# Starting the feed-forward inside attention's tail, and layer-norm operands in PSUM

## The chip, the cores and the metric

The kernel runs on one core of a Trainium2 chip. The metric is the device time in microseconds of one execution of the whole program. The core's engines are TensorE (PE; its weight loads are the row PEld), VectorE (DVE), ScalarE (ACT), GpSimd (POOL) and SyncE (SP), which issues most DMA transfers. Each engine runs its own list of instructions in the written order; semaphores order the engines among each other.

## The reference, cut to what matters

One layer on 16 sequences of 256 tokens with 512 features: a state-space kernel makes the tokens, latent attention with a rotary part follows, then a feed-forward of width 2048.

```python
h = tok_ref(x, log_dt, log_w_real, w_imag, 512)            # [16, 256, 512]
n = layernorm(h)
q = n @ Wq                                                 # 16 heads, 32 nope + 64 rope
c_kv = n @ Wdkv; k_nope, v = split(c_kv @ Wukv); k_rope = n @ Wkr
scores = (q_nope . k_nope + rope(q_rope) . rope(k_rope)) / sqrt(96), causal
h = h + (softmax(scores) @ v) @ Wo
n = layernorm(h)
out = h + gelu(n @ proj1.T + b1) @ proj2.T + b2
```

## The kernel before

The program has three blocks one after the other, with a join of all engines between them: the token mixer, attention and the feed-forward. All matrix products except scores and probabilities are made of three float32r products of a high and a low part: ScalarE or GpSimd rounds a value to its high part ("hi"), VectorE or GpSimd subtracts to get the low part ("lo").

**Attention** works batch by batch (16 batches, b = 0 to 15) in stages whose order is written out by hand. `FILL` gives for each step of a batch the stages that are put between the head stages, with the batch they belong to relative to the current one. `attention_order` adds the head stages: at step s REC of head s-3, S of head s-1, EXP of head s-2, then the fill, then PV and PT. Every engine goes through the same list and does its own part of each stage. The names that matter: S makes scores of a head (TensorE) and their maxima (VectorE, L894); EXP the exponentials (ScalarE); REC the reciprocals (VectorE, L899) and the scaling (GpSimd, L721); PT transposes the probabilities (TensorE, L1002), copied out by ScalarE for the heads in `PT_ACT` and by VectorE for the others (L903; head 3 is VectorE's); PV of four heads (L1011) waits for the fourth head's copy, and its result becomes o_hi (ScalarE) and o_lo (VectorE, L906). WO is the output projection and its sum with h on VectorE (L888). XT and X2T transpose the normed tokens (L955) of the first and the second norm. QR makes rope parts of q, which VectorE multiplies (L849, L850), GpSimd adds (`add_rope`, L708) and SP scatters.

A layer norm has three stages: LNS or LN2S (`statistics` on VectorE), LNR or LN2R (`guess` on ScalarE), LNN or LN2N (`newton_step`, five operations on 128x2 elements on VectorE, L829 to L837, and `normalise` on GpSimd, L702). The second norm of the batch before, LN2N, stands at step 8, right behind QR 3 and in front of PT of head 2; steps 9 and 10 hold XT 0 and 1 of the next batch, and PV 0 comes at the end of step 10:

```python
    8: [("QR", 0, 3), ("LN2N", -1, 0)],
    9: [("XT", 1, 0)],
    10: [("XT", 1, 1)],
```

The last batch's tail, with nothing beside it, is PV 3, WO, LN2S, LN2R, LN2N, X2T; SP then stores x2, the normed and transposed tokens, and waits for it to land (L693) before the block ends.

**The feed-forward** runs over 8 chunks (c) of 512 tokens and 16 inner tiles (m) of 128 hidden features. `up(c, m)` is 12 products of 128x512 into one of two banks, ScalarE applies Gelu (L1139) and rounds, VectorE subtracts (L1150), and `down(c, m)` is 12 products into four banks. Before the first chunk SP loads x (L1082) and raw weights of each tile into a ring of three; GpSimd splits each tile's up and down weights (L1117 hi, L1119 lo), 32 splits in all; ScalarE loads tile 0's weights itself and rounds x (L1134), VectorE makes x_lo (L1103).

Of the kernel before, what the change touches and what calls it, by code (L numbers as in the profile page):

```python
# [503 lines left out]

PT_ACT = (0, 1, 2, 4, 8, 9, 12, 13, 14, 15)
# [56 lines left out]
def attention(nc, mixed, whi, wlo, ident, rope_tok, rope_feat, causal, h2_dram, x2_dram):  # L562

    with ExitStack() as ctx:
# [39 lines left out]
        x2_t = sb("x2_t", [P, KD, SEQ])  # L604

        shared = [bank(f"shared{i}", [P, 512]) for i in range(2)]
        s_bank = [bank(f"s_bank{i}", [P, 3 * P]) for i in range(2)]
        pt_bank = [bank(f"pt_bank{i}", [P, 3 * P]) for i in range(2)]
        pv_bank = bank("pv_bank", [P, SEQ])

# [19 lines left out]
        h2_ready, x2_ready, h2_stored, x2_stored = map(sem, ("h2_ready", "x2_ready", "h2_stored", "x2_stored"))  # L630
# [28 lines left out]
        def _(sp):  # L659
# [9 lines left out]
            for stage, b, n, bank_use in batches():  # L669
                if stage == "QR":  # L670
                    wait(sp, q_rope_ready, b, 4, n + 1)
                    wait(sp, done["S"], b, HEADS, 4 * n + 4 - HEADS)
                    for j in range(4):
                        for i in range(2):
                            sp.dma_start(q_t[32 * i:32 * i + 32, 4 * n + j, :],
                                         q_cos[32 * j:32 * j + 32, n % 2, i, :]).then_inc(q_rope_in[4 * n + j], 16)
                if stage == "QN":
# [15 lines left out]
            sp.wait_ge(x2_stored, 16 * BATCH)  # L693

        @block.gpsimd
        def _(pool):
            def normalise(j, b):
# [3 lines left out]
                for t in range(TT):  # L701
                    pool.tensor_scalar(xn[j][:, t, :], h_sb[:, b % 3, t, :], lnt[j][:, 4, t:t + 1],  # L702
                                       lnt[j][:, 5, t:t + 1], ALU.mult, ALU.add).then_inc(xn_ready[j], 1)
# [6 lines left out]
            for stage, b, n, bank_use in batches():  # L710
# [6 lines left out]
                if stage == "REC":  # L717
# [5 lines left out]
                    ins.then_inc(norm_ready, 1)  # L723
                if stage == "KRX":
# [10 lines left out]
        def _(act):  # L735
# [9 lines left out]
            for stage, b, n, bank_use in batches():  # L745
# [55 lines left out]
                if stage == "PV":  # L801
                    wait(act, done["PV"], b, 4, n + 1)
                    wait(act, done["WO"], b, 2, 0)
                    act.activation(o_hi[:, n, :], pv_bank[:], ACT.Copy).then_inc(o_hi_ready, 1)


        @block.vector
        def _(dve):
# [43 lines left out]
            for stage, b, n, bank_use in batches():  # L852
# [51 lines left out]
                if stage == "PV":  # L904
                    wait(dve, o_hi_ready, b, 4, n + 1)
                    dve.tensor_tensor(o_lo[:, n, :], pv_bank[:], o_hi[:, n, :].bitcast(F32),  # L906
                                      ALU.subtract).then_inc(o_lo_ready, 1)


        @block.tensor  # L910
        def _(pe):
# [28 lines left out]
            for stage, b, n, bank_use in batches():  # L940
# [72 lines left out]
                if stage in done:  # L1013
                    last.then_inc(done[stage], 1)

def feed_forward(nc, x2_dram, h2_dram, w_up, w_down, bias_up, bias_down, out):

    with ExitStack() as ctx:  # L1020
# [6 lines left out]
        def sem(name):  # L1027
            return ctx.enter_context(nc.semaphore(name))

        CH = 512  # L1030
        NC = TOKENS // CH
        NT = CH // P
        NM = HIDDEN // P
        RAW = 3
        G = 3
        up_hi = sb("up_hi", [P, NM, KD, P], F32R)
        up_lo = sb("up_lo", [P, NM, KD, P], F32R)
        down_hi = sb("down_hi", [P, NM, DIM], F32R)
        down_lo = sb("down_lo", [P, NM, DIM], F32R)
        raw = sb("raw", [P, RAW, 2, DIM])  # L1040
        b1 = sb("b1", [P, NM])
        b2 = sb("b2", [P, DIM])
        x_raw = sb("x_raw", [P, KD, CH])
        x_hi = sb("x_hi", [P, KD, CH], F32R)
        x_lo = sb("x_lo", [P, KD, CH], F32R)
        g_raw = sb("g_raw", [P, 2, CH])
        g_hi = sb("g_hi", [P, G, CH], F32R)
        g_lo = sb("g_lo", [P, G, CH], F32R)
        res = sb("res", [P, NT, DIM])
        up_bank = [bank(f"up_bank{i}", [P, CH]) for i in range(2)]  # L1050
        out_bank = [bank(f"out_bank{i}", [P, DIM]) for i in range(NT)]

        raw_in = [[sem(f"raw_{part}_in{i}") for part in ("up", "down")] for i in range(RAW)]
        x_in = [sem(f"x_in{k}") for k in range(KD)]
        bias_in, res_in, w_ready, w_half = map(sem, ("bias_in", "res_in", "w_ready", "w_half"))
        x_hi_ready, x_lo_ready, up_done, gelu_done, g_hi_ready, g_lo_ready = map(
            sem, ("x_hi_ready", "x_lo_ready", "up_done", "gelu_done", "g_hi_ready", "g_lo_ready"))
# [5 lines left out]
        def _(sp):  # L1063
            def load_x(c):
                sp.wait_ge(x_lo_ready, c * KD)
                sp.sem_inc(gate_sp, 1)
                for k in range(KD):
                    sp.dma_start(x_raw[:, k, :], x2_dram[:, k, bass.ds(c * CH, CH)]).then_inc(x_in[k], 16)
# [12 lines left out]
            for k in range(KD):  # L1081
                sp.dma_start(x_raw[:, k, :], x2_dram[:, k, 0:CH]).then_inc(x_in[k], 16)  # L1082
            for m in range(1, NM):
                if m >= RAW:
                    sp.wait_ge(w_ready, 2 * (m - RAW) + 2)
                sp.dma_start(raw[:, m % RAW, 0, :], w_up[:, m, :]).then_inc(raw_in[m % RAW][0], 16)
# [174 lines left out]
```

## Time and profile before

| what | value |
|---|---|
| median of 3 runs | 1792.87 us (1788.56 to 1793.14) |
| the profiled execution | 1789.97 us |
| its span | 1788.2 us |
| TensorE busy | 1654.3 us, 93% |
| VectorE busy | 812.5 us, 45% |
| ScalarE busy | 761.9 us, 43% |
| GpSimd busy | 661.1 us, 37% |
| mean granted clock of TensorE | 0.976 of full speed |
| attention, about | 216 to 1056 us of the span |
| feed-forward | 1059.85 us to the end |

The times of the profile count from the start of the span, and a busy time is the sum of an engine's instructions. The granted clock of a stretch is the mean of TensorE's two levels, 2.4 GHz (1.00) and 1.2 GHz (0.50). A time in brackets behind a row of the timeline is the engine's idle time just before it, with what ended it; "issue" means that the profile shows no releaser.

### The profile page before, as it was taken

The page shows a single profiled execution, that of the slowest core. Times are in us where ns is not written, and L with a number is a line of the kernel's source. Part 1 is how long each engine was busy: PE and PEld are TensorE (multiplying, and loading weights), DVE is VectorE, ACT ScalarE, POOL GpSimd, SP SyncE. Part 2 cuts the span into 40 slices and gives each one's busy share as a digit, 9 for nine tenths or more (in the row PEclk, how much of TensorE's full clock was granted, in tenths as well). Part 3 has the DMA queues.
Part 4 walks back from the last instruction along what each step waited for, and adds up shares of the span by engine and source line. Part 5 has one row for each costly group of instructions (what it writes and reads, how often), then busy time and mean ns, then how long its engine had stood idle before and what let it go on. Part 6 is the DMA issues. An engine that isn't in the chain of part 4 may idle for free. (4 is left out here: it accounts for less than half of the span.)

```text
span 1788.2 us, 32933 instructions
## 1 busy us (share of the span) xinstructions
PE 1654.3 (93%) x11552; PEld 1431.1 (80%) x11552; DVE 812.5 (45%) x2378; ACT 761.9 (43%) x2054; POOL 661.1 (37%) x895
## 2 busy tenths in 40 slices
PE   1888799999999999999999959999999999999998
PEld 1888688888988888888888847888888888888886
DVE  8995456666555766655666532211111111111111
ACT  5762255555555555455555542323232323232321
POOL 2885344545444544444544439511111111111110
PEclk9999799999999999999999979999999999999999
DMA  1342211222221222221222133210101010101000
GB/s 53 113 145 101 69 45 51 61 65 60 66 57 51 64 63 63 63 59 49 66 63 70 46 116 119 76 65 10 60 14 56 18 52 22 48 23 47 23 23 24
DMA packets 101409, 104.69 MB, mean 59 GB/s; under 512 B 17056, under 2 KB 75296, under 8 KB 101280
## 3 DMA queue, kind: packets, MB, share of 16 engines
q1 hardware_dynamic: 83712, 89.40, 16.2%
q10 hardware_dynamic: 17568, 13.63, 2.6%
q8 instruction: 73, 1.20, 0.3%
q14 instruction: 56, 0.46, 0.1%
HBM read 44.24 MB, written 33.55 MB: 44 GB/s over the span
## 5 line engine op out<-in xcount | busy, mean ns | idle before, releaser
L1150 DVE TENSOR_TENSOR g_lo<-g_raw,g_hi 128x512 fp32r<-128x512 f32 x128 | 100.3, 783 | 543.5 <-ACT g_hi L1142 543.5
L1139 ACT ACTIVATE g_raw<-up_bank,b 128x512 f32<-128x512 f32 x128 | 88.0, 687 | 498.1 <-PE up_bank L1170 498.1
L916 PE MATMUL shared<-xt_hi,whi 128*128 128x256 f32 x896 | 278.8, 311 | 1.8 <-DVE xt_lo L866 1.5
L721 POOL TENSOR_SCALAR probs<-probs,recips 128x128 f32<-128x128 f32 (+1 forms) x512 | 210.1, 424 | 186.6 <-DVE recips L899 186.5
L794 ACT ACTIVATE probs<-probs,neg_max 128x128 f32<-128x128 f32 (+1 forms) x512 | 227.4, 447 | 108.9 <-DVE neg_max L894 108.0
L918 PE MATMUL shared<-xt_hi,wlo 128*128 128x256 f32 x896 | 250.8, 280 | 0.0
L917 PE MATMUL shared<-xt_lo,whi 128*128 128x256 f32 x896 | 250.4, 280 | 0.0
L1168 PE MATMUL up_bank<-x_hi,up_hi 128*128 128x512 f32 x512 | 201.6, 394 | 12.2 <-POOL up_lo L1119 11.4
L1170 PE MATMUL up_bank<-x_hi,up_lo 128*128 128x512 f32 x512 | 202.9, 396 | 0.0
L1180 PE MATMUL out_bank<-down_hi,g_hi 128*128 128x512 f32 x512 | 202.6, 396 | 0.0
L1181 PE MATMUL out_bank<-down_lo,g_hi 128*128 128x512 f32 x512 | 202.5, 396 | 0.0
L1182 PE MATMUL out_bank<-down_hi,g_lo 128*128 128x512 f32 x512 | 202.4, 395 | 0.0
L1169 PE MATMUL up_bank<-x_lo,up_hi 128*128 128x512 f32 x512 | 201.2, 393 | 0.0
L1103 POOL TENSOR_TENSOR x_lo<-x_raw,x_hi 128x512 fp32r<-128x512 f32 x28 | 35.3, 1292 | 422.5 <-ACT x_hi L1134 422.5
L916 PEld LDWEIGHTS shared<-xt_hi,whi 128*128 128x128 f32 x896 | 169.6, 189 | 14.3 <-DVE q_sin L850 6.5
L894 DVE CUSTOM_DVE_ANT_0 probs<-s_bank,mask 128x128 f32<-128x128 f32 (+1 forms) x512 | 160.3, 351 | 38.8 <-PE s_bank L994 36.0
L917 PEld LDWEIGHTS shared<-xt_lo,whi 128*128 128x128 f32 x896 | 169.8, 190 | 2.5
L499 PE MATMUL ypsum<-vt,wts 128*64 128x128 f32 x2048 | 121.0, 283 | 53.3 <-DVE wts L457 44.9
L708 POOL TENSOR_TENSOR q_cos<-q_cos,q_sin 128x512 f32<-128x512 f32 x64 | 82.0, 1282 | 238.7 <-DVE q_sin L850 238.7
L918 PEld LDWEIGHTS shared<-xt_hi,wlo 128*128 128x128 f32 x896 | 169.1, 189 | 0.0
L499 PEld LDWEIGHTS ypsum<-vt,wts 128*64 128x64 f32 x2048 | 119.0, 143 | 55.1 <-DVE wts L457 48.6
L994 PE MATMUL s_bank<-k_t,q_t 96*128 96x256 f32 x512 | 159.9, 395 | 0.0
(164 smaller groups left out, 3150.1 us busy)
## 6 DMA issues: line engine op xcount, KB each, us to landing
q_t<-q_cos SPq DMA_DIRECT2D x512, 32.0 KB, 1.9
mixed<-ystage SPq DMA_DIRECT2D x32, 256.0 KB, 2.4
q_t<-q_nope SPq DMA_DIRECT2D x256, 32.0 KB, 1.8
h_dram<-h_sb SPq DMA_DIRECT2D x16, 512.0 KB, 2.8
x_dram<-x_t SPq DMA_DIRECT2D x16, 512.0 KB, 3.3
x_raw<-x_dram SPq DMA_DIRECT2D x32, 256.0 KB, 5.7
res<-h_dram SPq DMA_DIRECT2D x8, 1024.0 KB, 5.7
out<-res SPq DMA_DIRECT2D x32, 256.0 KB, 2.1
```

The lines of the kernel that those rows point to most:

```text
L499: last = pe.matmul(ypsum[p][rows, e, :], wts[:, b, (r * TT + t) * HE + he, :], v[:, b, t * HE + he, :], start=s == 0 and r == 0, stop=s == ...
L721: ins = pool.tensor_scalar(probs[:, n % RING, cols], probs[:, n % RING, cols], recips[:, n, t:t + 1], 1.0, ALU.mult, ALU.mult)
L794: ins = act.activation(probs[:, n % RING, cols], probs[:, n % RING, cols], ACT.Exp, bias=neg_max[:, n, t:t + 1], scale=-1.0, accum_out=sum ...
L916: pe.matmul(out, lh, rh, start=first and n == 0, stop=False)
L917: pe.matmul(out, lh, rl, start=False, stop=False)
L918: last = pe.matmul(out, ll, rh, start=False, stop=final and n == len(pairs) - 1)
L1168: pe.matmul(up_bank[m % 2][:], up_hi[:, m, k, :], x_hi[:, k, :], start=k == 0, stop=False)
L1169: pe.matmul(up_bank[m % 2][:], up_hi[:, m, k, :], x_lo[:, k, :], start=False, stop=False)
L1170: last = pe.matmul(up_bank[m % 2][:], up_lo[:, m, k, :], x_hi[:, k, :], start=False, stop=k == KD - 1)
L1180: pe.matmul(out_bank[t][:], g_hi[:, m % G, rows], down_hi[:, m, :], start=m == 0, stop=False)
L1181: pe.matmul(out_bank[t][:], g_hi[:, m % G, rows], down_lo[:, m, :], start=False, stop=False)
L1182: last = pe.matmul(out_bank[t][:], g_lo[:, m % G, rows], down_hi[:, m, :], start=False, stop=m == NM - 1)
```

## The change

- A new class `FeedForward` holds what both blocks need, and is made ahead of attention. Its raw weight ring lies over q's work buffers, its raw x over one slot of h and over `xn0`, its x_hi, x_lo, the first six up and down weight tiles and g over the attention weights `whi` and `wlo` that are no longer used. The two banks for up are the banks for scores.
- SP, at QR 3 of the last batch, waits for q's scatter and loads the raw weights of tiles 0 to 2, x of chunk 0 and the biases: twelve transfers.
- GpSimd, behind REC of the last head, splits up 0, down 0 and up 1. ScalarE rounds x behind PV 3, VectorE subtracts.
- TensorE makes up 0 and up 1 behind the last WO, in front of X2T. The feed-forward's first chunk starts at tile 2, and stands outside the loop on TensorE and ScalarE.
- SP's wait for the store of x2 moves behind the loads of all weights in the feed-forward.
- The norms: mean, variance and the Newton value s lie in a PSUM bank. The first operation is now (var + EPS) * g instead of g * g, the second s * g instead of s * v.

```diff
@@ newton_step @@
-                v, g, s, y, m = (lnt[j][:, k, :] for k in (0, 2, 3, 4, 5))
+                g, y, m = (lnt[j][:, k, :] for k in range(2, 5))
+                mean, var, s = (norm_bank[:, j, k, :] for k in range(3))
-                dve.tensor_tensor(s, g, g, ALU.mult).then_inc(newton[j], 1)
+                dve.scalar_tensor_tensor(out=s, in0=var, scalar=EPS, in1=g, op0=ALU.add, op1=ALU.mult).then_inc(newton[j], 1)
-                dve.tensor_tensor(s, s, v, ALU.mult).then_inc(newton[j], 1)
+                dve.tensor_tensor(s, s, g, ALU.mult).then_inc(newton[j], 1)
...
-                dve.tensor_tensor(y, g, s, ALU.mult).then_inc(newton[j], 1)
+                dve.tensor_tensor(y, s, g, ALU.mult).then_inc(newton[j], 1)
-                dve.scalar_tensor_tensor(out=m, in0=meanvar[j][:, :, 0], scalar=-1.0, in1=y,
+                dve.scalar_tensor_tensor(out=m, in0=mean, scalar=-1.0, in1=y,
@@ attention: banks @@
+        norm_bank = bank("norm_bank", [P, 2, 3, TT])
+        meanvar = [norm_bank[:, j, 0:2, :].rearrange("q x t -> q t x") for j in range(2)]
@@ attention, SP @@
+                if (stage, b, n) == ("QR", BATCH - 1, 3):
+                    wait(sp, q_rope_ready, b, 4, 4)
+                    for h in range(HEADS):
+                        sp.wait_ge(q_rope_in[h], 32 * BATCH)
+                    for i in range(2):
+                        sp.wait_ge(q_nope_in[i], 128 * BATCH)
+                    for m in range(2):
+                        ffn.load_weights(sp, m)
...
+                    for k in range(KD):
+                        sp.dma_start(ffn.x_raw[k], x2_dram[:, k, 0:CH]).then_inc(ffn.x_in[k], 16)
+                    ffn.load_weights(sp, 2)
...
-            sp.wait_ge(x2_stored, 16 * BATCH)
@@ attention, GpSimd, behind REC @@
+                    if (b, n) == (BATCH - 1, HEADS - 1):
...
+                        ffn.split_weights(pool, 0, 0)
+                        ffn.split_weights(pool, 0, 1)
+                        ffn.split_weights(pool, 1, 0)
@@ attention, ScalarE and VectorE, behind PV @@
+                    if (b, n) == (BATCH - 1, 3):
...
+                        ffn.round_x(act, 0)
...
+                    if (b, n) == (BATCH - 1, 3):
+                        ffn.split_x(dve, 0)
@@ attention, TensorE @@
+                if (stage, b, n) == ("WO", BATCH - 1, 1):
+                    wait(pe, max_ready, b, HEADS, HEADS)
+                    ffn.up_products(pe, 0, 0)
+                    ffn.up_products(pe, 0, 1)
@@ feed-forward, SP @@
+            for m in range(RAW, NM):
+                sp.wait_ge(w_ready, 2 * (m - RAW) + 2)
+                ffn.load_weights(sp, m)
+            sp.wait_ge(ffn.x2_stored, 16 * BATCH)
@@ feed-forward, GpSimd @@
+            ffn.split_weights(pool, 1, 1)
+            for m in range(2, NM):
+                for part in range(2):
+                    ffn.split_weights(pool, m, part)
@@ feed-forward, TensorE @@
+            def chunk(c, first):
                 for m in range(NM):
-                    up(c, m)
+                    if m >= first:
+                        up(c, m)
                     if m >= 2:
                         down(c, m - 2)
...
+            chunk(0, 2)
+            with pe.Fori(1, NC) as c:
+                chunk(c, 0)
```

The new functions on the tail's path are these:

```python
    def split_weights(self, pool, m, part):
        hi, lo = (self.up, self.down)[part][m]
        ...
        pool.wait_ge(self.raw_in[m % RAW][part], 16 * (m // RAW + 1))
        pool.tensor_scalar(hi, self.raw[:, m % RAW, part, :], 1.0, 1.0, ALU.mult, ALU.mult).then_inc(self.w_half, 1)
        pool.wait_ge(self.w_half, 2 * m + part + 1)
        pool.tensor_tensor(lo, self.raw[:, m % RAW, part, :], hi.bitcast(F32), ALU.subtract).then_inc(self.w_ready, 1)

    def up_products(self, pe, c, m):
        bank, (up_hi, up_lo) = self.up_bank[m % 2], self.up[m]
        pe.wait_ge(self.w_ready, 2 * m + 1)
        for k in range(KD):
            if m == 0:
                pe.wait_ge(self.x_lo_ready, c * KD + (k + 1))
            pe.matmul(bank[:], up_hi[:, k, :], self.x_hi[:, k, :], start=k == 0, stop=False)
            pe.matmul(bank[:], up_hi[:, k, :], self.x_lo[:, k, :], start=False, stop=False)
            last = pe.matmul(bank[:], up_lo[:, k, :], self.x_hi[:, k, :], start=False, stop=k == KD - 1)
        last.then_inc(self.up_done, 1)
```

## Rows read from the trace of the kernel before

**Rows 1.** TensorE's waits in the feed-forward: for whom, total us, times, longest.
```profile
PE up_bank L1168 <- POOL up_lo L1119: 11.4, 1, 11.4
PE up_bank L1168 <- ACT g_raw L1139: 0.8, 1, 0.8
```
**Rows 2.** Timeline of TensorE, attention, first and later of fifteen: start, us, idle in brackets.
```profile
280.68 1.51 PE L1011 MATMUL pv_bank<-probs_t,v_sb 128*32 128x256 f32 x16 [2.37 <-issue]
...
602.69 0.86 PE L1011 MATMUL pv_bank<-probs_t,v_sb 128*32 128x256 f32 x16 [2.44 <-issue]
...
1026.48 0.86 PE L1011 MATMUL pv_bank<-probs_t,v_sb 128*32 128x256 f32 x16 [2.50 <-issue]
```
**Rows 3.** Timeline of all engines, 598 to 603 us, ahead of PV 0.
```profile
598.84 0.42 DVE L831 TENSOR_TENSOR lnt<-lnt 128x2 f32<-128x2 f32 x1
...
599.22 1.27 POOL L708 TENSOR_TENSOR q_cos<-q_cos,q_sin 128x512 f32<-128x512 f32 x1
599.29 1.22 DVE L833 TENSOR_SCALAR lnt<-lnt 128x2 f32<-128x2 f32 x1
599.64 0.60 PE L955 MATMUL shared<-ident,xn 128*128 128x128 f32 x4
...
601.43 0.69 DVE L866 TENSOR_TENSOR xt_lo<-shared,xt_hi 128x512 fp32r<-128x512 f32 x1
...
602.04 0.55 DVE L903 COPY probs_t<-pt_bank 128x384 f32<-128x384 f32 x1
```
**Rows 4.** Two Newton lines over the span: duration ns min/median/max.
```profile
L831 DVE TENSOR_TENSOR lnt<-lnt x32: 160/266/1262, 183.7 to 1051.7; 128x2 f32<-128x2 f32 x32
L833 DVE TENSOR_SCALAR lnt<-lnt x32: 169/170/1224, 183.9 to 1051.9; 128x2 f32<-128x2 f32 x32
```
**Rows 5.** The same view, one line with a PSUM operand, one without.
```profile
L906 DVE TENSOR_TENSOR o_lo<-pv_bank,o_hi x64: 424/424/426, 230.8 to 1042.1; 128x256 fp32r<-128x256 f32 x64
L1150 DVE TENSOR_TENSOR g_lo<-g_raw,g_hi x128: 691/693/1759, 1073.7 to 1775.3; 128x512 fp32r<-128x512 f32 x128
```
**Rows 6.** Windows behind two of the fifteen holes: length, busy us, PEclk, DMA share, GB/s.
```profile
549.00:557.00 8.00, 8.00 (x62) 7.16 (x55) 4.58 (x21) 5.78 (x21) 3.70 (x9) 0.79 0.20 59
603.00:611.00 8.00, 7.96 (x82) 6.76 (x75) 5.75 (x27) 5.58 (x22) 4.42 (x11) 1.00 0.29 91
```
**Rows 7.** A window and a timeline row of the last batch's tail.
```profile
1040.00:1044.00 4.00, 2.37 (x24) 1.56 (x23) 0.42 (x1) 1.10 (x3) 0.00 (x0) 1.00 0.02 4
...
1042.68 0.47 PE L916 MATMUL shared<-whi,o_hi 128*128 128x512 f32 x1 [1.05 <-DVE o_lo L906]
```
**Rows 8.** Timeline from the last norm to the third inner tile; SP's wait.
```profile
1053.50 1.94 PE L955 MATMUL shared<-ident,xn 128*128 128x128 f32 x8 [5.08 <-POOL xn L702]
...
1056.10 0.60 SPq L690 DMA_DIRECT2D x_dram<-x_t  x1
...
SPq L693 <- DMA x_dram<-x_t: 2.7, 1, 2.7
...
1059.85 1.78 SPq L1082 DMA_DIRECT2D x_raw<-x_dram  x4
...
1060.97 1.28 ACT L1134 ACT_TABLE_LOAD   x1 [4.90 <-issue]
...
1076.05 0.47 PE L1168 MATMUL up_bank<-x_hi,up_hi 128*128 128x512 f32 x1 [0.78 <-ACT g_raw L1139]
```
**Rows 9.** Windows: the idle time ahead of X2T, and the feed-forward's first products.
```profile
1048.40:1053.40 5.00, 0.02 (x1) 0.00 (x0) 3.21 (x11) 0.41 (x2) 0.81 (x2) 0.87 0.28 105
1066.80:1072.50 5.70, 5.66 (x13) 4.42 (x14) 3.05 (x3) 2.05 (x3) 5.45 (x6) 0.50 0.77 259
```
**Rows 10.** GpSimd's splits (ns min/median/max) and ScalarE's Gelu (us in all, mean ns).
```profile
L1117 POOL TENSOR_SCALAR up_hi<-raw x16: 612/620/1063, 1064.3 to 1128.9; 128x512 fp32r<-128x512 f32 x16
L1119 POOL TENSOR_TENSOR up_lo<-raw,up_hi x16: 1277/1297/1694, 1065.0 to 1129.6; 128x512 fp32r<-128x512 f32 x16
...
L1139 ACT ACTIVATE g_raw<-up_bank,b 128x512 f32<-128x512 f32 x128 | 88.0, 687 | 498.1 <-PE up_bank L1170 498.1
```

More of the change, by code:

```diff
@@ L676, in _ @@
                                          q_cos[32 * j:32 * j + 32, n % 2, i, :]).then_inc(q_rope_in[4 * n + j], 16)
+                if (stage, b, n) == ("QR", BATCH - 1, 3):
[6 more added lines that the diff above has]
+                        ffn.load_weights(sp, m)
+                    wait(sp, done["XT"], b, 2, 2)
+                    sp.wait_ge(x2_stored, 16 * (CH // SEQ))
+                    sp.wait_ge(h2_stored, 16 * (BATCH - 2))
+                    wait(sp, xn_ready[1], BATCH - 3, 2, 2)
+                    for k in range(KD):
+                        sp.dma_start(ffn.x_raw[k], x2_dram[:, k, 0:CH]).then_inc(ffn.x_in[k], 16)
+                    ffn.load_weights(sp, 2)
+                    sp.dma_start(ffn.b1[:], ffn.bias_up).then_inc(ffn.bias_in, 16)
+                    sp.dma_start(ffn.b2[:], ffn.bias_down.rearrange("(a d) -> a d", a=1).to_broadcast([P, DIM])).then_inc(ffn.bias_in, 16)
                 if stage == "QN":
@@ L804, in _ @@
                     act.activation(o_hi[:, n, :], pv_bank[:], ACT.Copy).then_inc(o_hi_ready, 1)
+                    if (b, n) == (BATCH - 1, 3):
+                        wait(act, done["QR"], b, 4, 4)
+                        wait(act, done["QN"], b, 2, 2)
+                        ffn.round_x(act, 0)
         @block.vector
@@ L1028, in sem @@
             return ctx.enter_context(nc.semaphore(name))
-        CH = 512
-        NC = TOKENS // CH
         NT = CH // P
-        NM = HIDDEN // P
-        RAW = 3
         G = 3
[L1036 to L1045, printed above, removed]
+        b1, b2, x_raw, up_bank = ffn.b1, ffn.b2, ffn.x_raw, ffn.up_bank
+        g_hi, g_lo = ffn.g_hi, ffn.g_lo
         g_raw = sb("g_raw", [P, 2, CH])
-        g_hi = sb("g_hi", [P, G, CH], F32R)
-        g_lo = sb("g_lo", [P, G, CH], F32R)
         res = sb("res", [P, NT, DIM])
-        up_bank = [bank(f"up_bank{i}", [P, CH]) for i in range(2)]
-        out_bank = [bank(f"out_bank{i}", [P, DIM]) for i in range(NT)]
[L1053 to L1057, printed above, removed]
+        x_in, bias_in, w_ready, up_done, x_lo_ready = ffn.x_in, ffn.bias_in, ffn.w_ready, ffn.up_done, ffn.x_lo_ready
+        for table, name in ((ffn.up, "up"), (ffn.down, "down")):
+            shape = [P, KD, P] if name == "up" else [P, DIM]
+            for m in range(len(table), NM):
+                table.append((sb(f"{name}_hi{m}", shape, F32R)[:], sb(f"{name}_lo{m}", shape, F32R)[:]))
+        out_bank = [bank(f"out_bank{i}", [P, DIM]) for i in range(NT)]
+        res_in, gelu_done, g_hi_ready, g_lo_ready = map(sem, ("res_in", "gelu_done", "g_hi_ready", "g_lo_ready"))
         down_done, res_biased, out_ready, out_stored, gate_sp = map(
@@ L1122, in _ @@
             with pool.Fori(1, NC) as c:
-                split_x(pool, c)
+                ffn.split_x(pool, c)
                 add_bias(c)
@@ L1127, in _, with gelu @@
         def _(act):
-            act.dma_start(raw[:, 0, 0, :], w_up[:, 0, :]).then_inc(raw_in[0][0], 16)
-            act.dma_start(raw[:, 0, 1, :], w_down[:, 0, :]).then_inc(raw_in[0][1], 16)
-            with act.Fori(0, NC) as c:
-                act.wait_ge(up_done, c * NM)
-                for k in range(KD):
-                    act.wait_ge(x_in[k], c * 16 + 16)
-                    act.activation(x_hi[:, k, :], x_raw[:, k, :], ACT.Copy).then_inc(x_hi_ready, 1)
+            def gelu(c):
                 act.wait_ge(bias_in, 32)
@@ L1163, in up @@
                     pe.wait_ge(gelu_done, c * NM + (m - 1))
-                pe.wait_ge(w_ready, 2 * m + 1)
-                for k in range(KD):
-                    if m == 0:
-                        pe.wait_ge(x_lo_ready, c * KD + (k + 1))
-                    pe.matmul(up_bank[m % 2][:], up_hi[:, m, k, :], x_hi[:, k, :], start=k == 0, stop=False)
-                    pe.matmul(up_bank[m % 2][:], up_hi[:, m, k, :], x_lo[:, k, :], start=False, stop=False)
-                    last = pe.matmul(up_bank[m % 2][:], up_lo[:, m, k, :], x_hi[:, k, :], start=False, stop=k == KD - 1)
-                last.then_inc(up_done, 1)
+                ffn.up_products(pe, c, m)
             def down(c, m):
```

116 lines of the change are left out of this document (72 added, 44 removed).

## The prediction, made before the changed kernel was run

> **What bounds the kernel now.** I read the waits of TensorE first, stretch by stretch, and only then the engines' busy shares. In the feed-forward TensorE waits twice in 728 us, 11.4 and 0.8 us, both in the first 17 us of the block [rows 1]; the rest of that block is matrix products end to end, so an earlier start of its product number 25 is an earlier end. In attention TensorE is the bound too, with one regular hole: the view in order of time shows, once in each of fifteen batches, an idle time of 2.4 us in front of a PV stage [rows 2]. The reader is to see two things: a hole of 2.4 us that comes back every 53 us, and a start of the feed-forward that takes 11 us. Everything else in the diff matters only through these.
>
> What opens the regular hole? The timeline around 602 us tells it [rows 3]. TensorE has issued the second XT stage by 599.64 and is through about 600.25. PV 0 needs the transposed probabilities of head 3, which VectorE copies at 602.04 (L903); PV starts at 602.69, as that copy ends. VectorE has no idle time ahead of it: it runs, in its written order, the five small Newton operations of LN2N (L829 to L837), then REC, the maxima of S, the low part of XT (L866, 601.43), then L903. Two of the five are far too long for 128x2 elements: L831 takes 0.42 us, and L833 1.22 us. GpSimd's L708 runs from 599.22 for 1.27 us, so it ends at 600.49; L833, begun at 599.29, ends at 600.51. Over all 32 norms L831 ranges from 160 to 1262 ns and L833 from 169 to 1224 [rows 4], with the same operands. They wait for GpSimd's instruction. What does not stretch is an operation with one operand in PSUM: L906 took 424 to 426 ns in 64 instances all over attention, while the all-SBUF L1150 ranges from 691 to 1759 [rows 5], the long ones beside GpSimd's splits.
>
> **The change part by part: the norms.** Each of the five operations now has at most one SBUF input, since the mean, the variance and s lie in a PSUM bank; L833's successor reads and writes PSUM only. The number of operations is the same. If they behave as L906 does, LN2N loses (0.42 - 0.16) + (1.22 - 0.17) = 1.31 us of stall. Behind it on VectorE's queue stand REC, S, XT and L903, none of which had idle time, so L903 and PV 0 come 1.31 us sooner, and the hole shrinks from 2.44 to 1.13 us. Could something else be late next? S of that step and the first XT transposes are issued on TensorE before 599.64, so their VectorE parts find data; GpSimd's normalise begins at 600.5 instead of 601.0 and its user X2T comes a step later. I take the whole 1.31. Thirteen of fifteen batches show this pattern, two a single stall worth 1.1: 13 x 1.31 + 2 x 1.05 = 19.1 us. The bounds are 0 (the stall stays) and 15 x 2.44 = 36.6 (the hole closes). The norms at LNN stall by 0.1 us where VectorE then waits for TensorE: nothing. In SBUF-only form the last norm of the tail had no stall: nothing there either.
>
> No row has an operation of this size with its output in PSUM. The nearest with a PSUM input is L866, 0.69 us for 128x512 [rows 3]; all-SBUF L1150 takes 0.693 at the same size when undisturbed [rows 5]: the operand's place costs nothing, and I price it so.
> The Trainium skill (VectorE: DVE Perf Modes, the section on the TRN2 errata) has a rule that speaks against the change: a fixed part of 120 cycles with a PSUM source against 58 with an SBUF source; at its 0.96 GHz that is an estimated 65 ns more an operation, 0.32 us for five, and 15 x 0.32 = 4.8 us of the gain gone, 1752 instead of 1747. Rows 3 and 5 do not agree with it, and I go by them.
>
> **The clock.** After nine of the fifteen holes the granted clock is 0.79 or 0.80 over 8 us, after the other six it stays 1.00; the two rows of [rows 6] are one of each. At half speed a mean of 0.79 loses 0.21 x 8 = 1.68 us, nine times 15.1 us. Will a hole of 1.13 us still do it? In the tail a hole of 1.05 us follows two others of 1.03 and 0.58, in a stretch where TensorE is busy 2.37 of 4 us, and the clock stays 1.00 [rows 7]. I take it that it stays up: 15.1 us, with both ends (0 and 15.1) kept.
>
> **The tail.** Before: TensorE ends WO about 1048.4, sits 5.08 us until the last norm lets X2T begin at 1053.50, the store of x2 is issued at 1056.10, SP waits 2.7 us for it to land, the feed-forward's queues open at 1059.85 (0.45 us of hand-over), and the third inner tile's first product starts at 1076.05 [rows 8]. After:
> - The first two inner tiles (24 products of 128x512) go into the 5.08 us hole. Thirteen took 5.70 us at half clock [rows 9], so 0.22 each at full and 5.3 in all: X2T starts 0.2 to 0.4 us later, and gets that back since its transposes then run at full clock, which had fallen before them (0.87 in 1048.4 to 1053.4 [rows 9]). Net 0, bounds -0.3 and +0.5.
> - Their inputs must be there by 1048.4. GpSimd is idle by 1040 (no instruction in 1040 to 1044 [rows 7]); three splits of 0.62 + 1.30, at worst 1.06 + 1.69 [rows 10], end between 1045.8 and 1048.3, and the second up tile is wanted only at 1051. x: after o_lo at 1042.6, four roundings on ScalarE and four differences on VectorE at 0.69 to 1.76 [rows 5] end between 1046 and 1049.8; about 1047 by the middle. VectorE's h + WO of tile 0 stands behind them, tile 1's at 1048.5 as before. So 0, at worst 1.4 us. SP issues twelve more transfers and waits for q's scatter some 18 us ahead of this; behind it stands only the store of batch 14, for which nobody waits until the end. If that cover were gone the x loads would add their lateness one for one.
> - The wait for the landing of x2 moves past the weight loads: block start 1059.85 - 2.7 = 1057.15.
> - GpSimd then has two splits ahead of the third tile (down 1, up 2), their raw data loaded already: 2 x 1.95 = 3.9 us by the medians, 5.5 at worst [rows 10], plus 0.25 of start and hand-over: 1061.3, at worst 1062.9. ScalarE needs a table load of 1.28 [rows 8] and one Gelu of 0.69 [rows 10] from 1057.15: 1059.2, hidden under it.
> - The third tile starts 1076.05 - 1061.3 = 14.75 us sooner. But before, the first tiles had paid for the half clock (5.70 us at 0.50 [rows 9], a loss of 2.85) and now the third pays: TensorE idles over 6 us from 1055, and it lost its clock within the 5.08 us before X2T. 14.75 - 2.85 = 11.9 us.
> - Afterwards GpSimd makes a tile's two splits in 3.9 to 5.5 us against 24 products in 5.3 to 5.6, so TensorE does not wait. ScalarE's table loads fall from 16 to 15, off the path. Weight tiles in other SBUF places and an unrolled first chunk: no row tells a cost, taken as 0, within 1 us either way.
>
> **Sum**: 19.1 + 15.1 + 11.9 = 46.1 us. The profiled execution took 1789.97 us around a span of 1788.2; it should be 1743.9. The median of the runs, 1792.87, is 2.9 above it: 1746.8, so 1747. Runs of this kernel spread over 0.25%; a change under 0.3% (5.4 us) can't be told from none.
>
> **Rivals.**
> - The clock still falls after the shorter holes. For: it fell after nine alike and not after six alike, so the length is not the whole of it. Against: the tail's 1.05 us. If as often as now, 1792.9 - 31.0 = 1762; if half as often, 1754.
> - The stall stays, because the Newton steps still read or write one SBUF operand, or another queue entry holds PV 0. Against: L906. Only the tail is left: 1792.9 - 11.9 = 1781.
> - The tail gives nothing (x late, or GpSimd slow at the block's start), the norms all: 1792.9 - 34.2 = 1759.
> - Slower: the small operations with PSUM output are slow in themselves. LN2N's chain of five sits on the path fifteen times and takes about 2.3 us today, stalls included; to eat the tail's 11.9 and 5.4 more it must be (11.9 + 5.4)/15 = 1.15 us longer, 3.4 us or 0.65 us for each operation instead of a bare 0.16. From there it decides, and gives 1798. L866 at 0.69 for 512 elements speaks against it.
> - Nothing done: PV 0's hole and the start both keep their length, 1793. The code moves both, so little is left for it.
>
> **How the numbers follow.** Forecast 0.56 (own range 1741 to 1754, from the bounds of GpSimd's splits, x and the small costs), clock falls again 0.18, stall stays 0.10, tail gives nothing 0.06, more closes than I count (under 1741) 0.05, slower 0.03, nothing 0.02. The range 1738 to 1764 leaves out the stall that stays, the last two, and a little below: under 0.2. Faster 0.95, same 0.02, slower 0.03.
>
> **What would show it.** L831 and L833's successors at 0.16 to 0.2 us in every norm while L708 runs; the PV hole near 1.1 us; granted clock 1.00 in the 8 us after every hole; 24 products between 1048 and 1054 on the old scale and X2T right behind; 0.5 us between the x2 store's issue and the block's start; up tile 2 waiting for GpSimd's up_lo, at clock 0.50. The prediction is wrong if the hole keeps 2.4 us with short norms (another releaser), or if TensorE waits in WO or X2T.

## The result: 1738.46 us instead of 1793.01, and the profile after

| | before | after |
|---|---|---|
| median of 4 runs, us | 1793.01 (1788.56 to 1793.65) | 1738.46 (1736.48 to 1739.98) |
| ratio, 95% interval | | 0.970 (0.968 to 0.972) |
| profiled execution, its span, us | 1789.97, 1788.2 | 1736.48, 1734.7 |
| mean granted clock | 0.976 | 0.990 |
| VectorE busy, us | 812.5 | 790.4 |

The change is worth 54.6 us by the medians and 53.5 by the two spans; 46.1 was forecast. Both large parts, the norms and the tail, are there, and both are seen in rows that answer to those of before.

The hole in front of PV 0, timeline of TensorE in the changed kernel (three of fifteen, against [rows 2]):
```profile
276.91 0.86 PE L1121 MATMUL pv_bank<-probs_t,v_sb 128*32 128x256 f32 x16 [1.13 <-issue]
...
582.68 0.86 PE L1121 MATMUL pv_bank<-probs_t,v_sb 128*32 128x256 f32 x16 [1.13 <-issue]
...
989.61 0.86 PE L1121 MATMUL pv_bank<-probs_t,v_sb 128*32 128x256 f32 x16 [1.40 <-issue]
```
Twelve of the fifteen are 1.13 us, the others 1.20, 1.30 and 1.40. The cause stands ahead of it, in the timeline of all engines (against [rows 3]):
```profile
580.14 0.17 DVE L939 TENSOR_TENSOR norm_bank<-norm_bank,lnt 128x2 f32<-128x2 f32 x1
...
580.34 0.17 DVE L941 TENSOR_SCALAR norm_bank<-norm_bank 128x2 f32<-128x2 f32 x1
...
580.42 1.27 POOL L805 TENSOR_TENSOR q_work<-q_work 128x512 f32<-128x512 f32 x1
...
580.95 0.60 PE L1065 MATMUL shared<-ident,xn 128*128 128x128 f32 x4
...
582.03 0.55 DVE L1011 COPY probs_t<-pt_bank 128x384 f32<-128x384 f32 x1
```
L941 takes L833's place, and 0.17 us instead of 1.22. Over the span the view by line (ns min/median/max) has no stretched instance left, against [rows 4]; the third row is an operation that reads PSUM and writes SBUF:
```profile
L939 DVE TENSOR_TENSOR norm_bank<-norm_bank,lnt x32: 168/168/169, 183.7 to 1014.9; 128x2 f32<-128x2 f32 x32
L941 DVE TENSOR_SCALAR norm_bank<-norm_bank x32: 168/168/168, 183.9 to 1015.1; 128x2 f32<-128x2 f32 x32
L943 DVE TENSOR_TENSOR lnt<-norm_bank,lnt x32: 159/159/160, 184.1 to 1015.3; 128x2 f32<-128x2 f32 x32
```
The windows of 8 us behind the holes have a granted clock of 1.00 fifteen times out of fifteen; the first of these two stands behind a hole of 1.30 us (against [rows 6]):
```profile
532.00:540.00 8.00, 7.96 (x82) 6.76 (x75) 5.81 (x27) 5.58 (x22) 5.31 (x13) 1.00 0.34 100
583.00:591.00 8.00, 7.96 (x82) 6.76 (x75) 5.75 (x27) 5.58 (x22) 5.06 (x13) 1.00 0.33 98
```
The tail and the start of the feed-forward (timeline, against [rows 8]):
```profile
1016.86 1.19 PE L1065 MATMUL shared<-ident,xn 128*128 128x128 f32 x8
...
1018.71 0.60 SPq L788 DMA_DIRECT2D x_dram<-x_t  x1
1019.96 0.33 SPq L552 DMA_DIRECT2D q_work<-w_up  x1
...
1020.04 1.28 ACT L1217 ACT_TABLE_LOAD   x1 [1.35 <-PEq L647]
...
1024.05 0.77 PE L582 MATMUL up_bank<-whi 128*128 128x512 f32 x1 [6.00 <-POOL wlo L562]
```
and the window at the third tile (against [rows 9]):
```profile
1024.00:1028.00 4.00, 3.95 (x10) 3.17 (x11) 1.46 (x2) 0.00 (x0) 3.83 (x4) 0.51 0.35 114
```
X2T follows the 24 products with no idle time and takes 1.19 us, the block opens 1.25 us behind the store's issue instead of 3.75, and the third tile waits 6.00 us, for GpSimd.

**Where the 53.5 us are.** The lead of the changed kernel at the same instruction, read from the two timelines:

| stretch | lead gained, us | forecast |
|---|---|---|
| start to the first PV (229.43 against 226.91; not of the change, see "The start") | 2.5 | 0 |
| fifteen holes | 19.7 | 19.1 |
| clock behind them (first to last hole: 34.35 in all, less 19.7) | 14.6 | 15.1 |
| last hole to the third tile (1076.05 against 1024.05, a lead of 52.00) | 15.1 | 14.75 |
| half clock at the third tile | -1.9 | -2.85 |
| feed-forward's products, shorter by 0.35 in each of 8 chunks | 2.9 | 0 |
| behind the last product | 0.5 | 0 |

### The profile page after: what moved, and what is told of

Read it like the earlier page. It is cut to its first block and busy times, and to the rows that moved or that the text cites. A ratio compares the mean times of both kernels' runs of the same rounds, so it can differ in the third digit from the quotient of the medians.

```text
span 1734.7 us, 32887 instructions
## 1 busy us (share of the span) xinstructions
PE 1633.3 (94%) x11552; PEld 1416.4 (82%) x11552; DVE 790.4 (46%) x2378; ACT 739.7 (43%) x2039; POOL 660.4 (38%) x895
## 3 DMA queue, kind: packets, MB, share of 16 engines
q8 instruction: 76, 1.25, 0.3%
## 5 line engine op out<-in xcount | busy, mean ns | idle before, releaser
L1233 DVE TENSOR_TENSOR wlo<-g_raw,whi 128x512 fp32r<-128x512 f32 x128 | 100.3, 784 | 544.7 <-ACT whi L1220 544.7
L1026 PEld LDWEIGHTS shared<-xt_hi,whi 128*128 128x128 f32 x896 | 169.1, 189 | 14.6 <-DVE q_work L958 7.0
L1002 DVE CUSTOM_DVE_ANT_0 probs<-up_bank,mask 128x128 f32<-128x128 f32 (+1 forms) x512 | 160.3, 350 | 28.4 <-PE up_bank L1104 25.0
L805 POOL TENSOR_TENSOR q_work<-q_work 128x512 f32<-128x512 f32 x64 | 82.1, 1282 | 238.0 <-DVE q_work L958 238.0
L499 PE MATMUL ypsum<-vt,wts 128*64 128x128 f32 x2048 | 120.7, 283 | 53.5 <-DVE wts L457 44.9
L1104 PE MATMUL up_bank<-k_t,q_t 96*128 96x256 f32 x512 | 153.8, 382 | 0.0
L1112 PE MATMUL pt_bank<-ident,probs 128*128 128x128 f32 x768 | 128.3, 276 | 0.3 <-issue 0.3
L1256 PE MATMUL out_bank<-down_hi,whi 128*128 128x512 f32 x320 | 126.7, 396 | 0.0
L1257 PE MATMUL out_bank<-down_lo,whi 128*128 128x512 f32 x320 | 126.6, 395 | 0.0
L583 PE MATMUL up_bank<-wlo,up_hi 128*128 128x512 f32 x320 | 126.5, 395 | 0.0
L584 PE MATMUL up_bank<-whi,up_lo 128*128 128x512 f32 x320 | 126.4, 395 | 0.0
L582 PE MATMUL up_bank<-whi,up_hi 128*128 128x512 f32 x320 | 126.3, 395 | 0.0
```

The source lines that it names most:

```text
L499: last = pe.matmul(ypsum[p][rows, e, :], wts[:, b, (r * TT + t) * HE + he, :], v[:, b, t * HE + he, :], start=s == 0 and r == 0, stop=s == ...
L582: pe.matmul(bank[:], up_hi[:, k, :], self.x_hi[:, k, :], start=k == 0, stop=False)
L583: pe.matmul(bank[:], up_hi[:, k, :], self.x_lo[:, k, :], start=False, stop=False)
L584: last = pe.matmul(bank[:], up_lo[:, k, :], self.x_hi[:, k, :], start=False, stop=k == KD - 1)
L1002: ins = dve.tensor_tensor_reduce(probs[:, n % RING, cols], s_bank[n % 2][:, cols], mask[:, cols], -SCALE, 3.0e38, ALU.add, ALU.min, neg_ma ...
L1026: pe.matmul(out, lh, rh, start=first and n == 0, stop=False)
```

## Experiments: one part of the change at a time

The ratios are to the kernel before, each against runs of it on the same chip.

**The norms alone.** The kernel before, with the changed `newton_step`, and
```diff
-        meanvar = [sb(f"meanvar{j}", [P, TT, 2]) for j in range(2)]
+        norm_bank = bank("norm_bank", [P, 2, 3, TT])
+        meanvar = [norm_bank[:, j, 0:2, :].rearrange("q x t -> q t x") for j in range(2)]
...
+        gap = sb("gap", [P, 16])
```


> The kernel before with nothing but the norms' operands moved to the PSUM bank; a gap of 64 bytes keeps attention's buffers where they were. Theory (the norms are the larger part): in each of fifteen batches the hole in front of PV 0 falls from 2.44 to about 1.13 us and the clock no longer falls behind it, so attention loses 34 us from the first hole on, and about 36.9 us if the 2.5 us found ahead of the first PV belong to the norms too. 1793.0 - 34 to 37 = 1756 to 1759, ratio 0.979 to 0.981. Rival (the changed tail or the other layout shortened attention): 1793, ratio 1.000, hole still 2.44. Feed-forward pairs of tiles stay at 5.56 us.

Measured: 1759.33 us against 1793.16, ratio 0.982 (0.979 to 0.985), 33.8 us less. Holes of 1.13 us as in the changed kernel, fifteen windows at clock 1.00:
```profile
584.28 0.86 PE L1014 MATMUL pv_bank<-probs_t,v_sb 128*32 128x256 f32 x16 [1.13 <-issue]
```
The rival falls. Its first PV starts at 228.72, and its pairs of tiles take 5.56 and 5.60 us by turns, 5.58 in the mean, not 5.56 as expected. The start is explained further down, the pairs are not.

**The tail alone.** The changed kernel with the old `newton_step` and its operands in SBUF.
```diff
-                mean, var, s = (norm_bank[:, j, k, :] for k in range(3))
+                v, g, s, y, m = (lnt[j][:, k, :] for k in (0, 2, 3, 4, 5))
```


> The changed kernel with the norms' operands back in SBUF, all the rest of the change kept. Theory: attention as before with its 2.44 us holes and nine falls of the clock; the tail gives 15.1 us to the third inner tile less 1.5 us more of half clock, and the feed-forward 2.5 us by faster products of the first six tiles: 16 us in all, 1777, ratio 0.991. By the prediction's own sum it would be 11.9 us, 1781. Rival (the pieces need each other, because early splits lengthen the last batches when the norms still wait): less than 8 us, above 1785.

Measured: 1772.91 us, ratio 0.990 (0.986 to 0.994), 20.3 us less. The holes are back at 2.43 us and the clock falls after eight:
```profile
596.49 0.86 PE L1120 MATMUL pv_bank<-probs_t,v_sb 128*32 128x256 f32 x16 [2.43 <-issue]
```
The rival falls, but the expectation, 1777 (or 1781 by the prediction's sum), is missed too: in the profiled execution the first PV came 2.7 us sooner than before (226.77 against 229.43) and the clock fell once less, worth 1.7 us, and neither belongs to the tail. 33.8 + 20.3 = 54.1 against 54.6 for both: the parts add up, each within some 6 us by its interval, and neither needs the other.

**One operation with two SBUF inputs.**
```diff
-                dve.tensor_scalar(s, s, -0.5, 1.5, ALU.mult, ALU.add).then_inc(newton[j], 1)
+                s2 = lnt[j][:, 5, :]
+                dve.tensor_scalar(s2, s, -0.5, 1.5, ALU.mult, ALU.add).then_inc(newton[j], 1)
...
-                dve.tensor_tensor(y, s, g, ALU.mult).then_inc(newton[j], 1)
+                dve.tensor_tensor(y, s2, g, ALU.mult).then_inc(newton[j], 1)
```


> The changed kernel, but the third Newton operation writes s to SBUF, so that the fourth, y = s * g, has two SBUF inputs; four of five operations stay as changed. Theory (an operation with two SBUF inputs waits until GpSimd's running instruction ends, and one such operation waits as long as several): the fourth operation of LN2N takes about 1.1 to 1.2 us beside GpSimd's addition of q's parts, the hole goes back to 2.2 to 2.4 us, and the clock falls again after some of them: 1738.5 + 17 to 34 = 1755 to 1773. Rival (each operation pays its own share, or only operations of the old kind of tensor_scalar wait): hole 1.1 to 1.4 us, 1738 to 1743.

Measured: 1762.58 us, ratio 0.983 (0.980 to 0.987). The timeline of the two engines shows the third operation unstretched and the fourth waiting:
```profile
592.01 0.16 DVE L942 TENSOR_SCALAR lnt<-norm_bank 128x2 f32<-128x2 f32 x1
592.09 1.27 POOL L805 TENSOR_TENSOR q_work<-q_work 128x512 f32<-128x512 f32 x1
592.21 1.18 DVE L944 TENSOR_TENSOR lnt<-lnt 128x2 f32<-128x2 f32 x1
...
595.36 0.86 PE L1122 MATMUL pv_bank<-probs_t,v_sb 128*32 128x256 f32 x16 [2.13 <-issue]
```
L944 ends at 593.39, GpSimd's addition at 593.36. The hole is 1.13 + (1.18 - 0.16) = 2.15, seen 2.13; I had said 2.2 to 2.4, since I forgot that the second operation's 0.26 us behind another GpSimd instruction stays saved. Fourteen of the holes are 2.07 to 2.14, one stayed at 1.28; the clock fell after seven. So one operation with two SBUF inputs is enough, and it waits until GpSimd's instruction ends. It is not the only kind that waits: L833 of before is a `tensor_scalar` with one SBUF input and its output in SBUF, and took 1.22 us [rows 3]; no run gives that kind back alone.

**The hole filled again, wholly and by half.** In both, `n` operations are added ahead of LN2N's steps, whose results nobody uses.
```diff
                 wait(dve, guess_ready[j], b, 2, 2)
+                if j == 1 and b < BATCH - 1:
+                    for t in range(n):
+                        dve.bn_stats(filler[:, t, :], h_sb[:, b % 3, t, :])
```


> The changed kernel with two added bn_stats of 128x512 on VectorE (one SBUF input, result not used) ahead of LN2N's Newton steps in batches 0 to 14, 1.29 to 1.36 us together: the old delay without the old wait. Theory (the hole's length, by whatever cause, decides about the clock): holes of 2.4 to 2.5 us, the clock falls after about nine of fifteen and costs 1.7 us each: 1738.5 + 19.7 + 15 = 1773, ratio to before 0.989. Rival (the clock fell for another reason, such as the waiting of VectorE or GpSimd): holes of 2.4 us but clock 1.00 after each: 1758, ratio 0.981.

> The changed kernel with one added bn_stats (0.67 us) ahead of LN2N's Newton steps in batches 0 to 14. Theory: holes of 1.7 to 1.8 us, so 9 to 10 us from the holes alone; the clock falls after fewer of them than the 7 to 9 of fifteen seen at 2.1 to 2.4 us, say 0 to 5, at 1.7 us each: 1748 to 1757. Rival (the clock falls as often as at 2.4 us): 1761 to 1764.

Measured: with two, 1774.28 us, ratio 0.989 (0.986 to 0.993), thirteen holes of 2.31 (the others 2.46 and 2.59) and the clock down after nine of fifteen. With one, 1749.82 us, ratio 0.977 (0.975 to 0.979), fourteen holes of 1.72 us with the clock at 1.00, and a last one of 2.00 us with it down. With two operations added, two holes alike in the timeline:
```profile
600.01 0.86 PE L1126 MATMUL pv_bank<-probs_t,v_sb 128*32 128x256 f32 x16 [2.31 <-issue]
652.09 0.86 PE L1126 MATMUL pv_bank<-probs_t,v_sb 128*32 128x256 f32 x16 [2.31 <-issue]
```
and the windows behind them (granted clock third from the end):
```profile
600.30:608.30 8.00, 7.96 (x82) 6.76 (x75) 5.78 (x27) 5.61 (x22) 4.49 (x11) 1.00 0.30 93
652.40:660.40 8.00, 8.00 (x63) 7.21 (x55) 4.52 (x22) 5.71 (x21) 3.64 (x9) 0.79 0.20 61
```
With one operation added, one hole of each length:
```profile
586.25 0.86 PE L1126 MATMUL pv_bank<-probs_t,v_sb 128*32 128x256 f32 x16 [1.72 <-issue]
997.52 1.48 PE L1126 MATMUL pv_bank<-probs_t,v_sb 128*32 128x256 f32 x16 [2.00 <-issue]
```
and the windows behind them:
```profile
586.50:594.50 8.00, 7.96 (x82) 6.76 (x75) 5.83 (x27) 5.59 (x22) 4.55 (x11) 1.00 0.32 96
997.80:1005.80 8.00, 7.73 (x66) 6.15 (x60) 4.99 (x26) 5.79 (x22) 4.74 (x13) 0.80 0.37 105
```
The added operations, with one SBUF input each, never stretch, also where GpSimd's addition runs beside them (ns min/median/max):
```profile
L941 DVE BATCH_NORM_STATS2 filler<-h_sb x30: 674/681/685, 277.0 to 1020.1; 128x6 f32<-128x512 f32 x30
```
The filled hole has no wait of VectorE for GpSimd and loses the clock as the old one did: the wait matters through the idle time of TensorE alone. A longer hole loses the clock more often, but no length decides alone: see "The start" for one of 1.56 us that lost it and one of 2.48 us that kept it.

**What makes the feed-forward's products faster.** The changed kernel's pairs of tiles (an up and a down, 24 products) take 5.44 us up to m = 5 and 5.52 to 5.60 afterwards, by the distance of their Gelus; before, all took 5.56. Three layouts tested a first theory. All have this edit; the two of the changed kernel have gaps in attention as well, not shown.
```diff
-        self.b1 = ctx.enter_context(nc.sbuf_tensor("b1", [P, NM], F32))
+        self.b1 = ctx.enter_context(nc.sbuf_tensor("b1", [P, 2 * NM], F32))[:, 0:NM]
```


> The changed kernel with the 64-byte bias table allocated as 128 bytes, so that every large tensor of the feed-forward (weight tiles 6 to 15, g_raw, res) starts at a multiple of 128 bytes in its partition instead of 64 beside one; x_hi, x_lo, g and tiles 0 to 5 lie in the old attention weights and start at such a multiple already. A gap of 64 bytes keeps attention's x and later buffers where they were. Theory (a product is faster where both its operands start at a multiple of 128 bytes: 0.2268 us against 0.232): the tile pairs 6 to 15 go from 5.57 to 5.44 us, 10 x 8 x 0.13 = 10 us less, 1728, ratio to before 0.964. Rival (the six fast tiles are fast because their operands lie in whi and wlo, wherever these start): pairs stay at 5.57, 1738, ratio 0.970.

> As the run before, and attention's tensors are allocated in multiples of 128 bytes too. Theory: attention's products with x parts, of 256 columns at 0.1137 us each, gain the same 2 per cent at most: 2700 products x 0.002 = up to 6 us, and as much again for the others, so 1718 to 1726. Rival (products of 256 columns do not show it): as the run before within 0.1 per cent.

> The kernel before with the bias table at 128 bytes and nothing else: x_hi, x_lo, g_hi, g_lo start at multiples of 128 bytes, the weights did so before. Theory: all pairs go from 5.56 to 5.44 us, 128 x 0.12 = 15 us less, 1778, ratio 0.991. Rival (place does not matter): 1793, ratio 1.000.

Measured: 1739.28 (ratio 0.971, 0.969 to 0.972), 1743.49 (0.974, 0.972 to 0.975) and 1794.92 (1.001, 1.000 to 1.002). The theory falls. In the kernel before with aligned x the pairs got slower, 5.59 us, and the rival's "place does not matter" falls with it; in the changed one tiles 6 to 15 stayed at 5.52 to 5.59, as that run's rival says; and attention with its tensors aligned has its PV stages 51.32 us apart instead of 50.93, which neither side expected. One thing in the first expectation is wrong: the gap of 64 bytes and the larger table together move attention's x and later buffers by 128 bytes. The PV stages stayed within 0.04 us of their distance.

The second theory came from the starts of the tensors in a partition, taken modulo 512 bytes ("aligned" is the bias table of 128 bytes):

| kernel, tiles | weights | x and g | a pair, us |
|---|---|---|---|
| before | 128 | 192 | 5.56 |
| before, aligned | 128 | 256 | 5.59 |
| after, 2 to 5 | 128 | 128 | 5.44 |
| after, 7 to 15 | 192 | 128 | 5.55 to 5.60 |
| after, aligned, 7 to 15 | 256 | 128 | 5.55 to 5.59 |

```diff
+        gap = sb("ff_gap", [P, 112])
         g_raw = sb("g_raw", [P, 2, CH])
```


> The changed kernel with a gap of 448 bytes ahead of g_raw, so that weight tiles 6 to 15 start at 128 beyond a multiple of 512 bytes, as whi, wlo (x_hi, x_lo, g, tiles 0 to 5) do. Theory (a product is fast where its two operands start at the same place within 512 bytes: in the six fast tiles they differ by 0, in all slower layouts seen by 64 or 128 bytes): all pairs of tiles at 5.44 us, 10 tiles x 8 chunks x 0.14 = 11 us less than the changed kernel: 1727, ratio to before 0.964. Rival (the low part of the memory, or whi and wlo as such, are faster): pairs 6 to 15 at 5.55 to 5.6 us, 1738, ratio 0.970.

Measured: 1727.20 us (1726.67 to 1729.76), ratio 0.9635 (0.961 to 0.966). ScalarE's Gelu marks the rhythm of the pairs; the changed kernel first, then this one, tiles of chunk 3 (start, us, idle in brackets):
```profile
1338.71 0.69 ACT L1217 ACTIVATE g_raw<-up_bank,b 128x512 f32<-128x512 f32 x1 [4.24 <-PE up_bank L584]
1344.27 0.69 ACT L1217 ACTIVATE g_raw<-up_bank,b 128x512 f32<-128x512 f32 x1 [4.21 <-PE up_bank L584]
1349.87 0.69 ACT L1217 ACTIVATE g_raw<-up_bank,b 128x512 f32<-128x512 f32 x1 [4.24 <-PE up_bank L584]
```
```profile
1336.49 0.69 ACT L1218 ACTIVATE g_raw<-up_bank,b 128x512 f32<-128x512 f32 x1 [4.09 <-PE up_bank L584]
1341.93 0.69 ACT L1218 ACTIVATE g_raw<-up_bank,b 128x512 f32<-128x512 f32 x1 [4.09 <-PE up_bank L584]
1347.37 0.69 ACT L1218 ACTIVATE g_raw<-up_bank,b 128x512 f32<-128x512 f32 x1 [4.09 <-PE up_bank L584]
```
Every pair is at 5.44 us, a chunk at 87.04 instead of 88.57: 8 x 1.53 = 12.2 us, and 11.3 by the medians. This is the fastest kernel of the study, and the rival falls: tiles 6 to 15 lie outside `whi` and `wlo` and are as fast. A narrower rival stands: in every fast case both operands start at 128, so that this place itself, and not the same place, may be what is fast; no run has both at another.

**The same places in attention, with early splits.**
```diff
+        gap = sb("gap", [P, 48])
         xt_hi = sb("xt_hi", [P, KD, SEQ], F32R)
...
+        gap2 = sb("gap2", [P, 32])
         o_hi = sb("o_hi", [P, KD, SEQ], F32R)
```


> Both runs before in one kernel, and attention's xt, ck, k_t, q_t, v, probs and o start at 128 beyond a multiple of 512 bytes too. Theory of the place: feed-forward 11 us, early splits 2 us, and attention's batches, 50.93 us apart in the changed kernel and 51.32 with xt 256 bytes off, come to 50.0 to 50.7: 1715 to 1723, ratio 0.957 to 0.961. Rival: 1736, ratio 0.968.

Measured: 1731.34 us, ratio 0.965 (0.963 to 0.968), 4.1 us more than the run before. The feed-forward keeps 87.04 us a chunk; PV stages are 51.27 us apart. In attention the same places cost 0.34 us a batch, and the theory is missed. The traces tell which products pay: those of 256 columns with xt, some 155 of them a batch, start every 0.1191 us instead of every 0.1170, which makes 0.33 us. In both slower layouts, this one and the aligned one, xt starts at the same place as the weights modulo 256 bytes (128 and 384 against 128); in the faster ones it does not (448 and 64). Nor does the same place make attention's products of 128x512 fast as such. Those of stage V have both operands at 128 here (start, us, TensorE's timeline):
```profile
509.66 0.40 PE L1030 MATMUL shared<-whi,ck_hi 128*128 128x512 f32 x1
509.89 0.40 PE L1031 MATMUL shared<-wlo,ck_hi 128*128 128x512 f32 x1
510.13 0.39 PE L1032 MATMUL shared<-whi,ck_lo 128*128 128x512 f32 x1
```
They come 0.23 and 0.24 us apart, as in the changed kernel, where ck starts at 448. Why is open.

**More splits in the tail.**
```diff
                         ffn.split_weights(pool, 1, 0)
+                        ffn.split_weights(pool, 1, 1)
+                        ffn.split_weights(pool, 2, 0)
```


> The changed kernel with two more of GpSimd's splits (down 1, up 2) in attention's tail. Theory (GpSimd's two splits are what the third tile waits for): the third tile then waits for ScalarE's table load and first Gelu alone, about 1.9 us less, and TensorE idles 4 us instead of 6, which may save up to 0.9 us of half clock: 1.9 to 2.8 us, 1736. Rival (the splits delay the last norm or x): X2T later by more than 1 us, no gain, 1738 to 1740.

Measured: 1737.83 us, ratio 0.969 (0.966 to 0.972), not to be told from the changed kernel. The trace shows what happened:
```profile
1022.93 0.50 PE L582 MATMUL up_bank<-whi 128*128 128x512 f32 x1 [4.03 <-ACT g_raw L1219]
```
The third tile waits for ScalarE, and 4.03 us instead of 6.00, as expected; it runs at half clock all the same. Its last hole ends 0.79 us later than in the changed kernel, by its start (below), and its span of 1733.4 us is 1.3 shorter: about 2 us gained, less than the spread of the medians can show.

**SP's wait put back.**
```diff
             sp.wait_ge(h2_stored, 16 * BATCH)
+            sp.wait_ge(x2_stored, 16 * BATCH)
```


> The changed kernel with SP's wait for the store of x2 back at the end of attention. Theory: the feed-forward's first instruction stands 3.7 us behind the store's issue instead of 1.3 us, the third tile starts 2.4 to 2.7 us later: 1741, ratio 0.9715. Rival (the join of the engines takes as long anyway): within 1 us of the changed kernel.

Measured: 1743.55 us, ratio 0.973 (0.970 to 0.976), 5.1 us more than the changed kernel.
```profile
230.90 0.86 PE L1122 MATMUL pv_bank<-probs_t,v_sb 128*32 128x256 f32 x16 [0.65 <-issue]
...
1022.65 0.60 SPq L788 DMA_DIRECT2D x_dram<-x_t  x1
1026.38 0.33 SPq L552 DMA_DIRECT2D q_work<-w_up  x1
...
1030.47 0.77 PE L582 MATMUL up_bank<-whi 128*128 128x512 f32 x1 [8.48 <-POOL wlo L562]
```
3.73 us from the store's issue to the block's first transfer against 1.25: the wait's place is worth 2.5 us, as expected, and the rival falls. The rest of its distance lies ahead of all this: in this execution the first PV started at 230.90, in the changed kernel's at 226.91.

**The start.** The 2.5 us ahead of the first PV do not belong to the change. That stage starts at 226.77 to 230.90 us in the profiled executions of the fourteen kernels, with old and new norms and tails mixed. Two things stand ahead of it: a wait of TensorE for q's first transfers at about 216 us, a sixteenth hole, and the clock behind it. The waits in the kernel before and in the changed one:
```profile
216.70 0.58 PE L993 MATMUL s_bank<-k_t,q_t 96*128 96x128 f32 x1 [2.54 <-DMA q_t<-q_cos]
215.37 0.69 PE L1103 MATMUL up_bank<-k_t,q_t 96*128 96x128 f32 x2 [1.56 <-DMA q_t<-q_work]
```
and the window behind it in the kernel before, in the changed one, and in the kernel before with nothing but the bias table moved:
```profile
216.00:227.00 11.00, 10.30 (x56) 9.51 (x57) 6.28 (x32) 5.56 (x23) 5.91 (x13) 0.70 0.16 38
216.00:227.00 11.00, 10.35 (x71) 9.20 (x73) 8.18 (x42) 7.70 (x29) 7.67 (x17) 0.87 0.14 35
216.00:227.00 11.00, 9.54 (x72) 8.71 (x76) 8.65 (x43) 8.12 (x32) 8.09 (x17) 1.00 0.16 39
```
A clock of 0.70 loses 3.3 us of the 11, one of 0.87 loses 1.4: with the 1.0 us of shorter wait that is an estimated 2.9, for 2.5 seen. The third of these has the attention of the kernel before and a wait of 2.48 us, kept its clock, and has its first PV at 226.83, 2.6 us sooner. The changed kernel lost the clock behind a hole of only 1.56 us. What decides about the clock, and whether it belongs to the program or to the single execution, no run tells: each kernel has one profile.

## Why the prediction was right, and where a step missed

The time forecast was 1747 us. The measured 1738.46 lies half a microsecond inside the stated range of 1738 to 1764, and below the 1741 to 1754 that the forecast itself was given: it is the case "more closes than I count", which had a chance of 0.05. By the spans 53.5 - 46.1 = 7.4 us were not forecast. Of these the two parts, as priced, make up 1.4; the start is 2.5, the feed-forward's products 2.9 and the end 0.5.

- **The norms, 1.31 us for each hole.** Right: 2.44 to 1.13. The cause named, an operation that waits until GpSimd's instruction ends, was shown by giving back one pair of SBUF inputs. The whole queue behind it moved, as said; nothing else was late. The reason "at most one SBUF input" is too wide: L833 had one only, and waited. Its successor has none.
- **The price of PSUM operands.** Right by the rows: the medians of the five are 159 to 168 ns, against 0.16 to 0.17 us for each of the five in the undisturbed norm of the tail before. The Trainium skill (VectorE: DVE Perf Modes, the TRN2 errata) has a fixed part of 58 cycles for SBUF to SBUF and of 120 for PSUM to SBUF, from which the prediction estimated 65 ns more an operation. They are not seen here: L943, which reads PSUM and writes SBUF, takes 159 ns at the median.
- **The clock, 15.1 us.** Right in size (14.6) and in its mechanism as far as runs reach. That a hole of 1.13 us keeps the clock was read from one gap of the tail, which is thin. It held: eight kernels have the short holes, 1.12 to 1.41 us, and the clock stays at 1.00 behind all 120; it stays behind 14 of 1.72. Of the holes of 2.07 to 2.79 us in five kernels 41 of 74 lost it. But 1.56 us was enough at the start of attention in the changed kernel, and 2.00 in the last batch of the half filled one. Length makes the loss likely and does not decide it.
- **The tail to the third tile.** Right within 0.4 us: products in the hole, X2T at full clock, the wait's place, two splits. ScalarE's table loads in the feed-forward fell from 16 to 1 and not to 15; they were off the path, as said.
- **The third tile's half clock, 2.85 us.** Mis-sized: I took the whole cold stretch of before, 5.7 us. It lasts 3.9 us now, from 1024.05 on, and costs 1.9.
- **"Weight tiles in other SBUF places: taken as 0, within 1 us either way."** This step failed. The same lines of code take 2.9 us less, and another gap of 448 bytes takes 11 to 12 off. The trace of before held a hint that I did not use: products of the same shape come every 0.230 us in `up` and every 0.233 in `down`.
- **The start, not in the sum.** 2.5 us of the difference come from neither part but from a hole and a clock that vary between executions. They fell on the favourable side; that is luck.

## What to carry to other kernels

Look at tiny operations whose maximum is far above their median: when they sit in one engine's queue ahead of a copy that TensorE waits for, one such wait can open a hole, and the hole can cost the clock on top. A VectorE operation with two SBUF inputs beside a busy GpSimd is the first suspect, a `tensor_scalar` from SBUF to SBUF the second, and operands in PSUM were the cure for both here. After a change of layout compare the rhythm of equal products, not only the waits.

## What the runs showed of the hardware that was not expected

In the feed-forward, products of 128x512 float32r come every 0.2268 us (5.44 for 24) when weights and data both start at 128 modulo 512 bytes in their partitions, and every 0.231 to 0.233 when they start 64 or 128 bytes apart. Neither a modulus of 256 nor the place 128 itself is told apart from "the same place modulo 512". It is no rule for all products: with 256 columns the same place modulo 256 slowed attention's batches from 50.93 to 51.27 and 51.32 us, and attention's own products of 128x512 in stage V stayed at 0.23 to 0.24 us with both operands at 128. Nor do the places explain all in the feed-forward: `up` and `down` of the kernel before have the same two places and come every 0.230 and 0.233 us, and with the places unchanged the norms alone changed its pairs from 5.56 to 5.58 us. A further influence is open.
